# One more stage of lag in the attention slots, and the first feed-forward product placed before the context product

## The diff under test

A slot now spans five pairs in place of four. The second feed-forward product, the sum with its norm statistics and the second turn belong to the pair three back (`summed`), and the output product and the output add to the pair four back (`closed`); the first feed-forward product stays two back (`fed`) and stands between the transposes and `pv`. The turn of the first norm, projection and output product come ahead of the transposes; key, query, value and folding products are placed anew around them; GELU is cut into two halves around ScalarE's context copy. The values of a chunk's first two pairs are computed in the last slot of the chunk before. There are 36 slots in place of 35.

```diff
--- before.py
+++ after.py
@@ -918,8 +918,7 @@
                     slot(c, p)
             for c in range(NCH - 1, NCH + 1):
                 for p in range(PAIRS):
-                    if c < NCH or p < 3:
-                        slot(c, p)
+                    slot(c, p)
 
         def back(c, p, lag):
 
@@ -1085,7 +1084,7 @@
                     pe.wait_ge(row_done, 2)
                 else:
                     pe.wait_ge(abias_done, PAIRS * c - 3)
-                    pe.wait_ge(gelu_done, count(FT * PAIRS * (c - 1)))
+                    pe.wait_ge(y_done, count(PAIRS * c - 5))
                 apart(pe)
                 for r in range(4):
                     rows = slice(32 * r, 32 * r + 32)
@@ -1113,8 +1112,10 @@
                 x.then_inc(kq_ps, 1)
 
             def value_tile(n, i):
-                if since(n, 1):
+                if i == 1:
                     pe.wait_ge(abias_done, PAIRS * n)
+                elif since(n, 1):
+                    pe.wait_ge(qt_done, KT * n + 1)
                 else:
                     pe.wait_ge(vw_done[0], 2)
                 for b in range(2):
@@ -1192,6 +1193,8 @@
                 if i == 0:
                     pe.wait_ge(v0_done, 4 * (q + 1))
                     pe.wait_ge(v1_done, 4 * (q + 1))
+                if i == 3 and before(q, NCH - 1):
+                    pe.wait_ge(v0_done, 4 * (q + 2))
                 if i == 1 and before(q, NCH - 1):
                     pe.wait_ge(vw_done[0], 2 * (q + 2))
                 if i == 2 and before(q, NCH - 1):
@@ -1214,14 +1217,13 @@
             def turn_x1(q, i):
                 u = PAIRS * q + i
                 pe.wait_ge(xh1, u + 1)
-                pe.wait_ge(xout_done, count(KT * (u - 1)))
+                pe.wait_ge(x2t_done, count(KT * (u - 1)))
                 turn(ln1, x1t_ps)
 
             def turn_x2(q, i):
                 u = PAIRS * q + i
                 pe.wait_ge(xh2, u + 1)
-                if not (isinstance(u, int) and u == UNITS - 1):
-                    pe.wait_ge(x1t_done, KT * (u + 2))
+                pe.wait_ge(xout_done, KT * u)
                 turn(ln2, x2t_ps)
 
             def ff_up(q, i):
@@ -1230,8 +1232,10 @@
                 pe.wait_ge(y_done, u)
                 if isinstance(u, int) and u == 0:
                     pe.wait_ge(ld_w, LD_W)
-                if i == 0 and before(q, NCH - 1):
-                    pe.wait_ge(vw_done[1], 2 * (q + 2))
+                if isinstance(u, int) and u == 0:
+                    pe.wait_ge(vw_done[1], 4)
+                if i == 3 and before(q, NCH - 2):
+                    pe.wait_ge(vw_done[1], 2 * (q + 3))
                 for half in range(2):
                     for j in range(4):
                         f = 4 * half + j
@@ -1242,8 +1246,6 @@
 
             def ff_down(q, i):
                 u = PAIRS * q + i
-                if i == 3 and before(q, NCH - 2):
-                    pe.wait_ge(vw_done[1], 2 * (q + 3))
                 for k in range(FT):
                     if k % 4 == 0:
                         pe.wait_ge(gelu_done, FT * u + k + 4)
@@ -1253,6 +1255,7 @@
             def out_proj(q, i):
                 u = PAIRS * q + i
                 pe.wait_ge(x2t_done, KT * (u + 1))
+                pe.wait_ge(x1t_done, KT * (min(u + 3, UNITS) if isinstance(u, int) else u + 3))
                 for m in range(KT):
                     for k in range(KT):
                         x = mm(psum[:, 3, m * P:(m + 1) * P], wout[:, k, m * P:(m + 1) * P], x2T[:, k, :],
@@ -1260,43 +1263,45 @@
                 x.then_inc(wout_ps, 1)
 
             def slot(c, p):
-                projected, fed, closed = back(c, p, 1), back(c, p, 2), back(c, p, 3)
+                projected, fed, summed, closed = (back(c, p, lag) for lag in (1, 2, 3, 4))
+                last = not before(c, NCH - 1)
                 if opens(c):
                     scores(c, p)
                 if first_slot(c, p, 0):
                     gate_weights()
                     bias_rows()
                     fold_values(0)
+                    value_tile(0, 0)
+                if summed:
+                    ff_down(*summed)
                 if fed:
                     turn_x1(*fed)
                 if projected:
                     project(*projected)
-                if fed:
-                    ff_up(*fed)
-                if p == 1 and before(c, NCH - 1):
-                    fold_values(c + 1)
-                if closed:
-                    turn_x2(*closed)
-                if opens(c):
-                    if p == 0:
-                        value_tile(c, 0)
-                    if p == 2 and before(c, NCH - 1):
-                        key_tile(c + 1, 0)
-                    if p == 3 and before(c, NCH - 1):
-                        query_tile(c + 1, 0, 4)
-                    transposes(c, p)
                 if closed:
                     out_proj(*closed)
                 if opens(c):
+                    transposes(c, p)
                     if p == 0:
                         value_tile(c, 1)
-                    if p == 2 and before(c, NCH - 1):
+                    if p == 1 and not last:
+                        fold_values(c + 1)
+                    if p == 2 and not last:
+                        key_tile(c + 1, 0)
+                    if p == 3 and not last:
+                        query_tile(c + 1, 0, 4)
+                        query_tile(c + 1, 1, 4)
+                if fed:
+                    ff_up(*fed)
+                if opens(c):
+                    pv(c, p)
+                if summed:
+                    turn_x2(*summed)
+                if opens(c):
+                    if p == 2 and not last:
                         key_tile(c + 1, 1)
-                    if p == 3 and before(c, NCH - 1):
-                        query_tile(c + 1, 1, 4)
-                    pv(c, p)
-                if fed:
-                    ff_down(*fed)
+                    if p == 3 and not last:
+                        value_tile(c + 1, 0)
 
             pe.wait_ge(ld_first, LD_FIRST)
             for g in range(KT):
@@ -1471,7 +1476,8 @@
                         op1=ALU.add).then_inc(xout_done, 1)
 
             def slot(c, p):
-                projected, closed = back(c, p, 1), back(c, p, 3)
+                projected, summed, closed = (back(c, p, lag) for lag in (1, 3, 4))
+                last = not before(c, NCH - 1)
                 if opens(c):
                     maxima(c, p)
                     shift(c, p)
@@ -1479,26 +1485,26 @@
                     gate_weights()
                     bias_rows()
                     fold_copy(0)
-                if closed:
-                    add_ff(*closed)
                 if opens(c):
                     sums(c, p)
-                if closed:
-                    normalise(1, ln2, *closed, rstd2, xh2)
                 if projected:
                     add_bias(*projected)
-                if p == 1 and before(c, NCH - 1):
-                    fold_copy(c + 1)
+                if summed:
+                    add_ff(*summed)
                 if opens(c):
                     copy_pT(c, p)
+                    if p == 1 and not last:
+                        fold_copy(c + 1)
                 if projected:
                     fuse(*projected)
+                if summed:
+                    normalise(1, ln2, *summed, rstd2, xh2)
                 if closed:
                     residual(*closed)
                 if opens(c):
                     if p == 0:
                         values(c)
-                    if p == 3 and before(c, NCH - 1):
+                    if p == 3 and not last:
                         queries(c + 1, 4)
                 if projected:
                     normalise(0, ln1, *projected, rstd1, xh1)
@@ -1524,7 +1530,7 @@
                 ac(kT[:, g, :], psum[:, 4 + g, :], ACT.Identity, bias=col("bk_is", g)).then_inc(kt_done, 1)
 
             def values(n):
-                act.wait_ge(pv_ps, PAIRS * n)
+                act.wait_ge(pv_ps, count(PAIRS * n - 2))
                 act.wait_ge(v_ps, 2 * n + 1)
                 for half in range(2):
                     for h2 in range(2):
@@ -1583,10 +1589,10 @@
                     ac(x2T[:, k, :], psum[:, 3, k * P:(k + 1) * P], ACT.Identity, bias=col("ln2_b", k),
                        scale=col("ln2_g", k)).then_inc(x2t_done, 1)
 
-            def gelu(q, i):
+            def gelu(q, i, half):
                 u = PAIRS * q + i
                 act.wait_ge(c_ps, u)
-                for f in range(FT):
+                for f in range(4 * half, 4 * half + 4):
                     if f % 4 == 0:
                         act.wait_ge(ff_ps, 2 * u + f // 4 + 1)
                     c0 = COL["b1"] + f
@@ -1594,30 +1600,36 @@
                        bias=cols[:, c0:c0 + 1]).then_inc(gelu_done, 1)
 
             def slot(c, p):
-                projected, fed, closed = back(c, p, 1), back(c, p, 2), back(c, p, 3)
-                if fed:
```

(39 more changed lines are left out.)

## The program it belongs to

```python
# x: (64, 64, 256), g: (64, 256); H = 16 heads of 16, K = 4 condition tokens
q = heads(x @ Wq + bq); k = heads(x @ Wk + bk); v = heads(x @ Wv + bv)
is_ctx = (softmax(causal(q @ k.T * scale)) @ v) @ Wo_is + bo_is
g_tokens = (g @ Wg + bg).reshape(B, K, D)
cs_ctx = (softmax(q @ heads(g_tokens @ Wk_cs + bk_cs).T * scale)
          @ heads(g_tokens @ Wv_cs + bv_cs)) @ Wo_cs + bo_cs
gate = sigmoid(concat(is_ctx, cs_ctx) @ Wgate + bgate)
y = ln1(x + gate * cs_ctx + (1 - gate) * is_ctx)
y = ln2(y + gelu(y @ W1 + b1) @ W2 + b2)          # W1: 256x1024, W2: 1024x256
x = x + (y @ Wout + bout)
x = x + rnn(x); x = x + lstm(x); x = x + conv_and_state_scan(x)   # not touched
```

## Where the time went without the edit

| | |
|---|---|
| profiled execution | 1093.25 us |
| its span | 1091.5 us |
| TensorE busy | 988.1 us, 91% |
| VectorE busy | 581.6 us, 53% |
| ScalarE busy | 494.7 us, 45% |
| GpSimd busy | 191.5 us, 18% |
| TensorE busy, 270 to 340 us | 63.79 of 70 us |
| granted clock, 270 to 340 us | 1.00 |
| first mask matmul of the scores, two slots four apart | 497.10 and 575.41 us |
| spread of the keys | 64 transfers, 64.0 KB, 2.4 us from issue to landing |

### Profiler output for the unedited kernel

One profiled execution on the slowest core, in us unless ns is written; L12 is line 12 of the kernel. 1 busy time (PEld: TensorE's weight loads), 2 busy tenths in 40 slices (PEclk: granted clock), 3 DMA queues, 4 the chain that ended last, 5 costly groups with the idle time before them and its releaser, 6 DMA issues. The chain is left out here.

```text
span 1091.5 us, 26255 instructions
## 1 busy us (share of the span) xinstructions
PE 988.1 (91%) x9518; PEld 732.2 (67%) x9518; DVE 581.6 (53%) x1473; ACT 494.7 (45%) x1293; POOL 191.5 (18%) x359
## 2 busy tenths in 40 slices
PE   6789899899899899899899986899999999998688
PEld 4567777677777777767667774577777777774445
DVE  2565656656656666656756652344444444443464
ACT  0244545545455464554645541434444444442444
POOL 1012222122212222222121221111111111110000
PEclk9989999999999999999999998999999999998889
DMA  8331121131221221121211022900000000000013
GB/s 272 108 111 20 59 78 27 53 80 38 67 63 38 63 58 47 51 56 58 58 38 40 9 86 62 162 13 14 14 13 13 14 14 12 14 14 11 2 39 116
DMA packets 72496, 57.49 MB, mean 53 GB/s; under 512 B 41216, under 2 KB 57088, under 8 KB 72448
## 3 DMA queue, kind: packets, MB, share of 16 engines
q1 hardware_dynamic: 72448, 56.84, 20.5%
HBM read 35.71 MB, written 12.71 MB: 44 GB/s over the span
## 5 line engine op out<-in xcount | busy, mean ns | idle before, releaser
L474 PE MATMUL psum<-arena 128*64 128x384 f32 x1024 | 201.4, 488 | 3.4 <-DVE arena L653 2.9
L1239 PEld LDWEIGHTS psum<-arena 128*128 128x128 f32 x1024 | 116.9, 192 | 16.7 <-issue 13.0
L1239 PE MATMUL psum<-arena 128*128 128x128 f32 x1024 | 121.9, 277 | 5.4 <-DVE arena L1444 3.2
L1250 PE MATMUL psum<-arena 128*128 128x256 f32 x512 | 118.9, 385 | 0.0
L480 PEld LDWEIGHTS psum<-arena 128*64 128x64 f32 x1024 | 72.0, 135 | 67.2 <-issue 67.2
L1250 PEld LDWEIGHTS psum<-arena 128*128 128x128 f32 x512 | 94.6, 190 | 14.3
L1386 DVE TENSOR_REDUCE arena<-psum 128x16 f32<-128x1024 f32 x32 | 39.2, 1225 | 119.3 <-PE psum L1154 119.3
L1575 ACT ACTIVATE arena<-psum,arena 128x128 f32<-128x128 f32 x64 | 25.8, 453 | 163.4 <-PE psum L1211 163.4
L1678 POOL TENSOR_TENSOR arena<-arena 128x1 f32<-128x1 f32 x64 | 35.1, 548 | 325.1 <-DVE arena L1455 325.1
L793 ACT ACTIVATE arena<-psum 128x256 f32<-128x256 f32 x64 | 24.6, 384 | 146.4 <-PE psum L474 146.4
L480 PE MATMUL psum<-arena 128*64 128x128 f32 x1024 | 90.2, 272 | 0.0
(11 more groups left out here) (169 smaller groups left out, 1956.7 us busy)
## 6 DMA issues: line engine op xcount, KB each, us to landing
arena<-in_xT SPq DMA_DIRECT2D x16, 512.0 KB, 3.7
vw_dram<-arena SPq DMA_DIRECT2D x32, 256.0 KB, 4.0
arena<-vw_dram SPq DMA_DIRECT2D x64, 128.0 KB, 2.8
arena<-arena SPq DMA_DIRECT2D x64, 64.0 KB, 2.4
arena<-in_x_nat SPq DMA_DIRECT2D x8, 512.0 KB, 3.5
arena<-taps_dram SPq DMA_DIRECT2D x2, 2048.0 KB, 19.1
arena<-arena SPq DMA_DIRECT2D x128, 32.0 KB, 2.9
out<-arena SPq DMA_DIRECT2D x16, 256.0 KB, 2.2
```

The source lines that it names most:

```text
L474: x = mm(psum[64 * h:64 * h + 64, 2 + r, 0:3 * P], src[:, k, :], w[:, k, 0:3, h * P:(h + 1) * P], start=False, stop=w is wh2 and k == 1, s ...
L1239: x = mm(psum[:, 6 + half, j * P:(j + 1) * P], w1[:, k, f * P:(f + 1) * P], x1T[:, k, :], start=k == 0, stop=k == 1)
L1250: x = mm(psum[:, 6, 0:D], hT[:, k, :], w2[:, k, :], start=k == 0, stop=k == FT - 1)
```

## Expected

TensorE bounds the attention part, leaving only its waits to win. Per chunk 6.3 - 1.6 - 0.6 = 4.1 us, 33 us in eight, less about 6 us fill and drain: 1092.6 - 27 = 1066 us, range 1052 to 1082.

## Timing with the edit

Faster: a run takes 2.4% less time than it did.

The changed kernel takes 1064.46 us (median of four runs, 1063.18 to 1065.59) against 1090.4 us (median of four, 1087.89 to 1095.69): ratio 0.9756, 95% interval 0.9713 to 0.9798. The profiled execution took 1064.87 us, with a span of 1063.1 us; the kernel before had 1091.5 us, so the spans differ by 28.4 us.

What follows compares the result with a forecast made beforehand.

Steps and rivals of the forecast that it cites:

- the late key spread: Key spread queued behind the residual reload, which waits for the output add: next scores wait 1.6 us a chunk, seven times.
- 6.3 us of waits gone: TensorE's attention waits, 34.4 us in a 430 us stretch, about 6.3 us a chunk; nearly all of the largest three go.
- 0.6 us of small new ones: Next scores wait some tenths for the context copy in two slots of four; 0.6 us a chunk is subtracted.
- filling and draining: Attention part: one stage more to fill and drain, with less filler in the first slots, costs about 6 us.
- its 1103 us for a spread released 6 us later: Strongest way to slower: a late output add costs each chunk more than the waits give; slower by over 1%: 0.03.
- the second norm's turn behind VectorE's scaling: TensorE wait in attention, 10.1 us in a 430 us stretch; goes because the turn comes long after its norm.
- the folding behind the bias add: TensorE wait in attention, 7.8 us in a 430 us stretch; goes as bias add ends at 8.0, transposes at 8.9.
- the context product behind ScalarE's copies: TensorE wait for copies of the transposes, 6.2 us in a 430 us stretch; the first feed-forward product covers them.
- its first part: Slot layout from the scores' end: softmax ready near 7.0 us, TensorE filled to 7.8 us, transposes end at 8.9 us.
- 33 us in eight chunks: Attention gain before fill and drain: 6.3 - 1.6 - 0.6 = 4.1 us a chunk.
- cover for the copies: In each slot the first feed-forward product, 3.8 us, covers the copies of the transposes before the context product.

## Looking back

### Why the prediction was right, and which terms were off

The prediction was 1066 us with a range of 1052 to 1082; the time is 1064.46 us. The kinds of gain and cost that it named were the right ones. That the total came within 2 us is luck: the gain of the new order was larger than predicted, the cost of the late key spread was larger by nearly as much, and some terms were left out.

**Main cause.** TensorE was busy nine tenths of the time in both kernels, with the same 9518 matmuls; the change is in how those follow each other. A chunk of four slots took 78.4 us before and 75.4 us after, 18.4 us over six chunks, and the first and last chunks gave 4.7 and 5.0 us. Before, value, key, query and folding products stood ahead of the softmax transposes and waited there for VectorE's bias add, and in the slot with the folding nothing long enough stood behind the transposes to cover their copies. Moving the transposes ahead of these products in the kernel before, with the copies in the same order and nothing else of the change, gave 1064.49 us, as much as the whole change. In the full new order this part is not alone. With the key spread issued early that order took 1039.0 us, 53 us less than before, and putting three of the four products back ahead of the transposes cost 15 to 17 of them.

**Where the luck lies.** The prediction set 6.3 us of waits gone against 0.6 us of small new ones in each of eight chunks, less 6 us for filling and draining: 40 us for the new order. It took off 1.6 us a chunk, 13 us, for the key spread. Measured were 53 us for the new order with the key spread early, and 25.5 us for the late spread. (Two slips in its arithmetic change little: it says that the spread's wait comes seven times but sums it eight times, and its 1103 us for a spread released 6 us later would be 1066 + 7 x 6 = 1108.)

**The waits that should go, went, but they are not all of the gain.** The prediction named three: the second norm's turn behind VectorE's scaling, the folding behind the bias add, and the context product behind ScalarE's copies. None is in the list of waits after. With the spread early a chunk took 71.65 us, 6.7 us less than the 78.3 us of the steady state before. Of these, 4.1 us are idle time of TensorE (6.3 before; 2.2 are left, in waits that the new order brought). The other 2.5 us are busy time: the same 630 or so matmuls kept TensorE busy for 69.5 us in place of 72.0. Two matmul groups without a wait between them overlap by 0.1 to 0.2 us in the profile, and 10 listed waits a chunk became 3. In another order of the same work, with 8 waits a chunk, busy time was 71.2 us. No list of waits counts this, and the prediction had no term for it.

**The new wait for the key spread: right in kind, too small.** The prediction foresaw that the key spread, queued behind a reload that waits for the output add of a unit closed one slot later than before, would hold up the next chunk's scores. It laid the landing of the spread at 20.8 us after the scores and was nearly right: the next scores started at 20.5. What it had wrong is when TensorE would want them, 19.2 us; TensorE was through at 18.0. Already its first part was too long, with the transposes at 7.8 us where they began at 7.2. So the wait was 2.1 to 3.3 us and not 1.6, in six chunks and not seven.

**Left out: the clock.** After five of these six waits TensorE's granted clock was 0.50, 1.2 GHz, for between 3 and 4 us, and the following slot took 18.1 us in place of 16.56: 1.6 us each. Wait and clock together cost 3.7 us a chunk over the six middle chunks, not 1.6. Issuing the spread ahead of the reload brought 1039.0 us, 25.5 us less, and from the second chunk of the attention part to its drain no half clock was left.

**Left out: the copy of the folded values.** The first feed-forward product follows the folding at once in the new order and writes two banks that the folding has filled; it waits 1.5 us a chunk for ScalarE's copy out of them. Moving the folding forward cut this wait to 0.3 us and raised another of up to 1.0 us in the same slot; a chunk stayed at 71.6 us and the time did not fall (ratio 0.9547 against 0.9521 with the folding in its place, intervals overlapping).

**Fill and drain: predicted 6 us, not seen.** The first chunk became 4.7 us shorter, but 1.7 us of that lie in its first slot, where the granted clock was lower before (0.93 against 1.00 over 25 to 50 us), and need not be the change's. From the last chunk's fourth slot to the recurrent part it is 50.25 us in place of 51.08. In 44 us from that slot's start TensorE was busy 39.7 us, against 35.8 before, so the deferred products found room there. Predicted were 33 us in eight chunks less 6 us; measured are 28.1 us in the chunks and a drain that costs nothing.

**What the parts do.** In the new order the first feed-forward product stands between transposes and context product. It is not needed there as cover for the copies, as the prediction had it: with the old lag, folding and output product behind the transposes took that wait away too. With the product put back ahead of the transposes in three of four slots, its GELU and the second norm's sum moved with it and the spread early, the kernel took 1059.38 us, 20.4 us more. The wait that appeared was the second turn's, for VectorE's output add to empty their shared bank. The sum of the second feed-forward product behind the softmax sums counts most: with that sum alone put back ahead of them the kernel took 1073.56 us, 34.6 us more, about 1.1 us a slot. VectorE then idled 1.11 us for the product, and the softmax sums, which the transposes wait for, began 5.1 us after the scores in place of 3.7. These effects don't add up: each is measured from the full new order, and the two kernels share the move of that sum.

**Is the extra stage needed?** For the gain as measured, no: 1064.49 us came with the old lag. With the spread early the new order reaches 1039.0 us, and the old lag with the transposes moved still waits 13.7 us in 430 us for the second norm's turn. Whether another order on VectorE could remove that wait with the old lag was not tried, so what the stage itself is worth stays open.

### What to carry to other kernels

On an engine that takes its list in order, put what the critical engine waits for next (here the softmax) ahead of what is only needed later, and place long independent products where the longest chain on the other engines must be hidden, counting shared banks that have to be emptied as well as the inputs. When a stage is closed later, follow its semaphore into every queue that waits for it: a reload of no urgency stood in front of an urgent transfer, and the swap of the two was worth as much as the whole change. When laying out a new slot, lay it out from the measured steps between the starts of two groups: 0.6 us too much before the transposes, and 1.2 us by the end of the slot, made a wait of 2.4 us look like 1.6. And a total that comes out right can hide two errors: one run with two queue entries swapped separated them here.

### What was not expected of the hardware

TensorE idles of 2.1 to 3.3 us, once a chunk in an otherwise full stream, were followed by a granted clock of 0.50 in five of six cases. In the sixth, after an idle of 2.56 us, the clock stayed at 1.00 (score matmuls 1.06 us, slot 16.56 us), so the length of the idle alone does not say whether the clock falls. The longest wait of the kernel before from its second chunk to 560 us, 2.02 us at 135 us, left the clock at 1.00. So a wait can cost well over its own length: 2.44 us of waiting and 1.6 us of slow work behind it.

Smaller: a wait breaks the overlap between two matmul groups, so that its price is above its listed idle time. 0.57 us listed was 0.73 us in the step (1.62 against 0.89 us), and over a chunk 8 waits in place of 3 came with 1.7 us more busy time for the same matmuls (71.2 against 69.5 us).
